# Values of self attention: one piece instead of two in the steps with under 512 queries

**Profiler page.** How to read it: one execution, slowest core, us unless ns; L and a number is a source line. 1 busy time by engine, 2 the same in 40 slices (tenths; PEclk the granted TensorE clock), 3 DMA queues, 4 the chain that set the end, 5 groups by cost and what they waited for, 6 DMA issues and landing times.

```text
span 902.8 us, 16939 instructions
## 1 busy us (share of the span) xinstructions
PE 833.6 (92%) x5970; PEld 530.3 (59%) x5971; DVE 532.6 (59%) x852; ACT 479.3 (53%) x1223; POOL 307.7 (34%) x734
## 2 busy tenths in 40 slices
PE   3999999999999988799999999997989989999995
PEld 1554544444444435545575665663878878888884
DVE  5637778777877602645546555554344765665661
ACT  1332376777777774166635536453126257667662
POOL 7350223322432240875535445542002500000077
PEclk9999999999999999799999999997999999999998
DMA  8532401220220005700000000000000575786134
GB/s 238 204 123 93 166 20 54 73 62 16 69 73 4 3 1 183 249 1 1 1 1 1 1 1 1 1 1 1 1 1 24 165 289 193 256 291 232 46 111 153
DMA packets 50025, 76.87 MB, mean 85 GB/s; under 512 B 6752, under 2 KB 36512, under 8 KB 49952
## 3 DMA queue, kind: packets, MB, share of 16 engines
q1 hardware_dynamic: 36384, 58.99, 19.7%
q10 hardware_dynamic: 12032, 12.72, 4.2%
q0 software_dynamic: 1536, 4.20, 1.5%
HBM read 52.95 MB, written 22.68 MB: 84 GB/s over the span
## 4 chain that ended last, share of the span: by engine, by line
PE 77%; ACT 8%; DVE 7%; POOL 4%; issue 2%; DMA 1%; DVEq 0%; ACTq 0%; SPq 0%; POOLq 0%
PE ps L967 68%; ACT probs L774 4%; PE ps L1234 3%; POOL xn_all L686 2%; PE ps L974 2%; ACT px L831 2%; POOL x_all L693 1%; PE ps L1399 1%; PE ps L1063 1%; DVE nmx L1585 1%; DVE nmax L1517 1%; DVE stats L1446 1%; ACT osb L779 1%; DMA x_all<-x_dram 1%; DVE xn_all L1456 1%
## 5 line engine op out<-in xcount | busy, mean ns | idle before, releaser
L1517 DVE TENSOR_REDUCE nmax<-ps 128x2 f32<-128x1024 f32 (+1 forms) x192 | 178.2, 955 | 53.6 <-PE ps L967 49.8
L774 ACT ACTIVATE probs<-ps 128x512 f32<-128x512 f32 (+3 forms) x384 | 167.9, 490 | 73.8 <-PE ps L967 71.0
L831 ACT ACTIVATE px<-ps,nmx 128x154 f32<-128x154 f32 x256 | 96.0, 387 | 94.6 <-DVE nmx L1585 94.6
L616 POOL TENSOR_SCALAR_AFFINE_SELECT probs<-probs 128x128 f32<-128x128 f32 x256 | 72.7, 292 | 201.5 <-ACT probs L774 197.9
L657 POOL TENSOR_SCALAR px<-px,rsx 128x128 f32<-128x128 f32 x256 | 90.8, 373 | 113.3 <-DVE rsx L1601 113.1
L967 PE MATMUL ps<-probs,vp 128*32 128x256 f32 (+3 forms) x1536 | 102.8, 340 | 4.8 <-ACT osb L779 3.1
L1777 DVE TENSOR_TENSOR wgu_l<-wgu,wgu_h 128x2048 fp32r<-128x2048 f32 x31 | 71.1, 2292 | 59.0 <-ACT wgu_h L891 58.0
L967 PE MATMUL ps<-qst,kst 50*128 50x512 f32 (+3 forms) x384 | 85.1, 439 | 8.5 <-ACT probs L774 5.8
L967 PEld LDWEIGHTS ps<-qst,kst 50*128 50x128 f32 x384 | 36.1, 183 | 70.9 <-ACT probs L774 64.1
L686 POOL DMA_INDIRECT xn_all<-expert_rows_out,pos x16 | 23.2, 1452 | 149.6 <-DMA expert_rows_out<-yo 145.0
L891 ACT CAST wgu_h<-wgu 128x2048 fp32r x31 | 59.1, 1907 | 26.3 <-issue 25.4
(11 more groups left out here) (202 smaller groups left out, 1483.5 us busy)
## 6 DMA issues: line engine op xcount, KB each, us to landing
wgu<-wgu_dram SPq DMA_DIRECT2D x16, 1024.0 KB, 6.0
wdn<-wdn_dram SPq DMA_DIRECT2D x16, 512.0 KB, 6.8
qk_parts<-qp SPq DMA_DIRECT2D x8, 512.0 KB, 4.6
qst<-qk_parts SPq DMA_DIRECT2D x32, 128.0 KB, 2.6
kst<-qk_parts SPq DMA_DIRECT2D x32, 128.0 KB, 2.7
qk_parts<-qp ACTq DMA_DIRECT2D x8, 512.0 KB, 4.4
expert_rows_in<-zeros SPq DMA_DIRECT2D x31, 128.0 KB, 3.2
expert_rows_out<-yo ACTq DMA_DIRECT2D x31, 128.0 KB, 2.3
```

The source lines that it names most:

```text
L616: pool.affine_select(out=t, in_=t, compare_op=ALU.is_ge, fill=0.0, base=0, pattern=[[1, P]], channel_multiplier=-1).then_inc(cut_ready, 1)
L774: act.activation(probs[:, v % P_SLOTS, 0:n], ps[:, 4 + v % S_SLOTS, 0:n], ACT.Exp, scale=SELF_SCALE).then_inc(p_ready, 1)
L831: ins = act.activation(px[:, s, i, 0:SK], ps[:, bank + i % 2, i // 2 * SK:i // 2 * SK + SK], ACT.Exp, bias=nmx[:, s, i:i + 1], accum_out=s ...
L1517: dve.tensor_reduce(dst, ps[:, slot:slot + 2, 0:n], AX.X, ALU.max, negate=True).then_inc(m_taken, 1)
```

**Timings so far.**

| what | before |
|---|---|
| time, median of 3 runs | 909.85 us (904.42 to 912.31) |
| the profiled execution | 904.64 us, span 902.8 us |
| TensorE (PE) busy | 833.6 us, 92% of the span |
| ScalarE (ACT) busy | 479.3 us, 53% |
| VectorE (DVE) busy | 532.6 us, 59% |
| value matmuls, `ps<-probs,vp` | x1536, 102.8 us |
| exponentials, `probs<-ps` | x384, 167.9 us |
| mean granted TensorE clock | 0.981 of full |

**Task.**

```python
x = x + attn(layernorm(x), Wq, bq, Wk, bk, Wv, bv, Wo, bo)
# attn, B=2, T=1024, 16 heads of 16:
att = jnp.einsum('bhqd,bhkd->bhqk', q, k) * scale
att = jnp.where(causal[None, None], att, -jnp.inf)
att = jax.nn.softmax(att, axis=-1)
y = jnp.einsum('bhqk,bhkd->bhqd', att, v)
...
x = x + xattn(layernorm(x), ctx_768, ...)
x = x + ffn(layernorm(x), ...)
```

**Patch.** Steps with under 512 queries do nothing at the place of the first piece; all their columns are multiplied at the place of the second, at the end of the next step. That piece then does the waits of both, and starts the accumulation where the step is a first one. Steps with 512 queries keep two pieces of 256 columns. The wait for the cut diagonal block stands at the second place only. Order and number of all other instructions stay.

```diff
--- before.py
+++ after.py
@@ -1082,17 +1082,21 @@
                 step = g * NST + k
                 q0 = max(qc * CT, kb * P)
                 n = (qc + 1) * CT - q0
-                cols = slice(n // 2, n) if part == 0 else slice(0, n // 2)
-                if part == 0:
+                whole = n < CT
+                if whole and part == 0:
+                    return
+                cols = slice(0, n) if whole else slice(n // 2, n) if part == 0 else slice(0, n // 2)
+                first = whole or part == 0
+                if first:
                     if k in (0, CB) and 2 * g + qc >= 1:
                         pe.wait_ge(o_copied, 2 * g + qc)
                     pe.wait_ge(p_ready, step * GH + GH)
-                if k < NDIAG and (part == 1 or n == P):
+                if k < NDIAG and part == 1:
                     pe.wait_ge(cut_ready, g * (NDIAG * GH) + (k * GH + GH))
                 at = q0 - qc * CT
                 for h in range(GH):
                     ins = mm(ps[VW * h:VW * h + VW, 7, at + cols.start:at + cols.stop], vp[s][:, kb, h, :], probs[:, (step * GH + h) % P_SLOTS, cols],
-                             k in (0, CB) and part == 0, k in (CB - 1, NST - 1))
+                             k in (0, CB) and first, k in (CB - 1, NST - 1))
                 if part == 1:
                     ins.then_inc(pv_done, 1)
 
```

**After the run.** New time over old: 1.0127, so slower.

| what | before | after |
|---|---|---|
| time, median of 4 runs each | 908.82 us (904.42 to 912.31) | 918.4 us (916.77 to 927.39) |
| ratio after / before, 95% interval | | 1.0127 (1.0071 to 1.0184) |
| measured once more, 11 runs against 13 | 913.67 us | 918.0 us, ratio 1.0074 (1.0027 to 1.0121) |
| the profiled execution, its span | 904.64 us, 902.8 us | 916.77 us, 915.0 us |
| mean granted clock in it | 0.981 | 0.965 |

Slower, by 0.7 to 1.3%. Executions of one kernel differ in how long TensorE's granted clock is at its lower level, and the ratio leaves out those that this disturbed most.

A forecast was written before the change was run, and what follows sets the result against it. In self attention TensorE is nearly full but alternates with ScalarE's exponentials, which free score banks. From 909.85 us, waits of 16 x 0.25 = +4 us, less what noise hides, gave 912.5 us, range 906 to 919.

The forecast's parts named there:

- these waits: Self attention, second pair of scores: TensorE waits 0.35 us with 256 queries, 0.2 with 128; behind that, 0.26 already there.
- Its three steps: Self attention, per step: net +0.2 us with 256 queries, +0.05 with 128, 0 in the step behind that.
- The price of a piece: Value matmuls on TensorE: about 0.155 us fixed plus 0.0016 per column; merging saves the fixed part 48 times, 7.4 us at best.
- the sum: Three self attention steps, twice in each of 8 groups: 16 x 0.25 = +4 us.
- the verdict: Whole kernel: 912.5 us, no change that matters; chance of staying within 1% 0.85.
- the noise of the three runs: Whole kernel: noise of three runs around 909.85 us, said to hide an unsized part of the +4 us.
- the few slow batches of the last group: Rival: pauses pull the clock down in every group, 1.4 us more in each of 8, about 924 us; over 1% slower 0.12.

**Why the prediction was wrong.**

**The main cause is the emptied place between the two pairs of scores.** The values of the step before filled the time in which ScalarE had to free a score bank. With them gone, TensorE waits 0.30 us in the step with 256 queries; in the next step with 512, where it had waited 0.26 us, it waits 0.50. What was moved is paid at the end of the step, where the time was already full. In the step with 256 queries the second pair of scores starts 0.92 us after the first instead of 1.01, so 0.09 us is saved, while the values at the end hold TensorE for 0.78 us instead of 0.47, 0.31 more: net +0.22. The three steps after those under 512 queries cost +0.22, +0.08 and 0 us, 0.6 us per group, 16 x 0.3 = 5 us over eight groups. That is 0.5% of the time, of a loss that was measured as 0.7 to 1.3%. The control is the kernel with both pieces moved and nothing merged: same waits (0.29 and 0.51 us), same distance per group (31.3 us against 30.7), 917.66 us, a ratio of 1.0085 (1.0054 to 1.0115).

The times bear it out where the clock is equal. When the two kernels were measured once more, the executions with a mean granted clock of 0.964 or 0.965 had a median of 913.67 us before (five) and of 917.09 after (four). Beside the kernel with both pieces moved it was 912.3 (ten), and that kernel's 917.66 (five). That is +3.4 and +5.4 us at the same clock.

**What was read rightly.** The prediction found these waits in the profile of before, at the right places and for the right reason. Its three steps were +0.2, +0.05 and 0 us, its total +4 us where the traces have 5. The price of a piece also held: it reckoned 0.155 us fixed and 0.0016 us a column, which makes 0.77 us for 384 columns, and 0.78 were measured.

**Where it failed: the step from the sum to the verdict, and the clock, which the sum put at nothing.** From 909.85 us and +4 it went to 912.5 us and to "no change that matters", taking something off for the noise of the three runs. Noise of the start value is no reason to shrink a sum; the sum itself gave 914. The measured ratios, 1.0127 (1.0071 to 1.0184) and, in a second measurement, 1.0074 (1.0027 to 1.0121), both exclude no change. The time, 918.4 us, still lay inside the range of 906 to 919, near its upper end, but not by the reckoning: the waits bring 909.85 to about 915, and by the profile what lies above that is the lower clock, for which the sum had no term.

**The clock was priced as the wrong thing.** As a rival, the prediction took the few slow batches of the last group, 1.4 us, and asked whether they would spread to all eight groups. (It set their 1.08 us beside the 0.53 of a narrower batch; a batch of the same 256 columns took 0.64 at the full clock.) They don't spread: in the changed kernel's first profile the seven groups with maxima run at the full clock. In its second one they have two falls, one before 140 us, as three of the four profiles of the unchanged kernel have it, and a dip to 0.83 between 190 and 210 us. What the first profile shows is one long stretch at 1.2 GHz from the last group's middle into the next stage, where 17.8 us between the last two output turns become 23.8 (a turn is the four transposes of a finished output). From the fourth-last of these turns to the last it is 53.85 us (303.78 to 357.63) against 46.43 (300.61 to 347.04): 7.4 us more, about 1 of them waits. Another 2.7 us are lost in the stage behind, where the third batch of transposes begins 10.81 us after the last turn instead of 8.09. So the stretch cost about 9 us between the first two profiles. With the 5 us of waits that is more than the 12.2 between their spans; the changed kernel was 0.5 us ahead at its first output turn (115.87 against 116.37), and about 1 us comes back in the later stages.

The stretch isn't the change's alone: of four profiles of the kernel before two had it too (23.03 us both times), and two hadn't (17.77 and 17.82). The first profile was one of those without, and so made the kernel before look better than its usual execution; that was luck of the draw. The Trainium skill, "TensorE: Matmul & The Clock Gate", section "What's actually happening", says that the clock follows how busy the engine has lately been, gives these two levels for it, and says that the number of matmuls which one kernel runs at the lower level varies from run to run. The traces agree on the levels and on the variation: 0.50 and 1.00 in full windows, and unchanged code with and without the stretch. Busy time by the profile doesn't tell the level here: in one execution of the unchanged kernel TensorE was busy for all of the 40 us from 110 to 150 us, at 0.50.

**What stays open.** The waits explain a ratio of 1.0055. The second measurement's interval holds it, the first one's begins above it, at 1.0071. One of the four changed runs in the first, 927.39 us, had a mean clock of 0.946 against 0.962 to 0.965 of the others; without it the quotient of the means is 1.010. Whether the change also makes the long stretch more frequent is not shown. Three observations lean that way. All four profiles of kernels with the values moved in the last group and its pauses unfilled had it. Six extra matmuls in those pauses brought the ratio down to 0.999 (0.9943 to 1.0037) with the 5 us of waits still in place. And a mean clock of 0.975 or more was seen in 8 of 46 executions of the kernel before, in none of 32 of the kernels with those pauses unfilled, and in 5 of 12 with the pauses filled. Against it stands that the stretch also came where the last group was left as before, in a kernel changed in the first seven groups and twice in the unchanged one; that a profile of the filled kernel had it too (24.55 us); and that over all executions of the second measurement the mean clock was the same, 0.961 before and 0.962 after.

**What to carry to other kernels.**

Before moving work off a place between two dependent instructions, ask what that work was covering: 0.46 us of values stood over a wait of some 0.3, and leaving that piece out, to save some 0.155 us of overhead, made the step 0.22 us longer. Two pieces of values issued side by side cost here what one piece costs (0.79 and 0.78 us), so the number of instructions in a batch was no reason to merge. Where unchanged code runs a stage at one of two clocks in one execution and at the other in the next, take several profiles of the kernel before, and compare executions with the same mean clock; the first profile may be the lucky one.

**What the runs showed of the hardware.**

Sixteen value matmuls of 192 columns in a row take 0.79 us and eight of 384 take 0.78, while a batch between other work has, by an estimate from batches of 192 and 128 columns (0.46 and 0.36 us), some 0.155 us on top of its columns. The expectation ahead of that run was that each piece would keep its own.

After the clock had fallen it stayed at the lower level while TensorE's rows were nearly without gaps: in the changed kernel it was busy for 9.15 of 10 us from 340 to 350 us at 0.50, and in the second profile of the kernel before for all of the 40 us from 110 to 150, also at 0.50. Ahead of the fall in the last group, from 320 to 330 us, it had been busy for 7.55 of 10 us in the changed kernel and for 8.77 in the third profile of the kernel before; in one profile of the kernel with extra matmuls in its pauses, at 9.00, no fall came. The last group of the same code, profiled four times, was at the lower level for long twice and for some 3 to 7 us twice.
